# A ternary feed-forward kernel on eight cores: reordered queues, one packed small input, squares of h by fp32 matmuls

### What does this kernel compute?

```python
# x: 32 x 64 x 512; a subject number per batch; weights of 8 subjects, 64 x 64 each
y  = einsum('bct,bcd->bdt', x, weights[subjects]) + bias[subjects]
w1 = ternary(W_fc)                    # 2048 x 512
h  = square(relu(y @ w1.T))           # 2048 hidden columns
hn = h * rsqrt(mean(square(h)) + eps) # over the hidden columns
out = x + hn @ ternary(W_proj).T      # 512 x 2048

def ternary(w):                       # groups of 64 values of a row, in bf16
    scale = mean(abs(group))
    return clip(round(group / scale), -1, 1) * scale
```

### What was edited?

Three things are changed.

1. **Small inputs.** The subject matrices come inside `small`, which grows from 128 x 70 to 128 x 582 words. It is the first transfer of SP's queue, x the second; ScalarE issues none. The subject's axis is now innermost, so the reduction runs over neighbours.
2. **Orders.** VectorE's loop becomes a written list with `scale(c)` ahead of `half(c + 1)`. ScalarE's `hidden` is cut into its three pieces, which stand between widenings and signs of later chunks. TensorE's `squares` move behind the first projections, and the idle matmuls are 12, 4, 2, 4 and 4 in place of 8, 4 and 6. `w1t` and `w2t` become one ring of five buffers, `h` and its two parts get a place for each quad, and `absolute` has two buffers, not three.
3. **Squares.** `squares(q)` multiplies the fp32 `h` with itself, eight matmuls of 128 columns; it waits for `h`, not for the low part. The Gram matrix and its diagonal are half as wide. The factor 2 of the relu goes into the constant of the root.

```diff
-        w1t = sb("w1t", [P, W1_BUFS, QUAD], F32R)
-        w2t = sb("w2t", [P, NQ, QUAD], F32R)
+        wt = sb("wt", [P, W_BUFS, QUAD], F32R)
...
-            act.dma_start(cond_sb[0:C, :, :], cond).then_inc(cond_in, 16)
-            act.dma_start(cond_sb[C:P, :, :], cond).then_inc(cond_in, 16)
-            sign(0)
-
-            act.wait_ge(cond_step, 3)
+            act.wait_ge(dve_consts, 3)
+            act.wait_ge(cond_step, 6)
             for b in range(2):
...
+            sign(0)
             sign(1)
...
             sign(4)
-            hidden(0)
             widen(3)
             sign(5)
-            hidden(1)
+            relu(0)
+            square(0)
             widen(4)
             sign(6)
-            hidden(2)
+            high(0)
+            relu(1)
             widen(5)
             sign(7)
+            square(1)
+            high(1)
             widen(6)
-            hidden(3)
             sign(8)
+            relu(2)
+            square(2)
             widen(7)
             sign(9)
+            high(2)
+            relu(3)
             widen(8)
+            square(3)
+            high(3)
...
-            LOW_IN = {5: 0, 6: 1, 7: 2, 8: 3}
-            for c in range(2, NC):
-                mask(c)
-                if c in LOW_IN:
-                    low(LOW_IN[c])
-                if c + 1 < NC:
-                    absolute(c + 1)
-                if c < LAST:
-                    ternary(c)
-                    half(c + 1)
-                    scale(c)
...
+            absolute(5)
+            mask(4)
+            ternary(4)
+            scale(4)
+            half(5)
...
+            absolute(7)
+            mask(6)
+            ternary(6)
+            low(0)
+            scale(6)
+            half(7)
...
+                if j == 2:
+                    low(3)
...
-                pe.wait_ge(h_lo_ready, q + 1)
+                pe.wait_ge(h_ready, q + 1)
                 for j in range(4):
                     for m in range(MT):
...
-                        nc.tensor.matmul(gram_ps[:, m, :].rearrange("p (a n) -> p a n", a=2), of_j[:, 0, rows],
-                                         of_j[:, :, rows], start=(q == 0 and j == 0 and m == 0), stop=False,
-                                         skip_group_check=True)
-                        mm = nc.tensor.matmul(gram_ps[:, m, 0:P], of_j[:, 1, rows], of_j[:, 1, rows], start=False,
...
+                        of_rows = h[:, q, j, m * P:(m + 1) * P]
+                        mm = nc.tensor.matmul(gram_ps[:, m, :], of_rows, of_rows,
...
-            idle(6)
+            idle(2)
             means(2)
             first_product(0)
             means(3)
             first_product(1)
             first_product(2)
+            idle(4)
             means(4)
+            idle(4)
             first_product(3)
             means(5)
             first_product(4)
             means(6)
-            squares(0)
             first_product(5)
             means(7)
+            projection(6)
+            means(8)
+            squares(0)
+            projection(7)
+            means(9)
             squares(1)
-            means(8)
-            projection(6)
+            projection(8)
             squares(2)
-            means(9)
-            projection(7)
             squares(3)
-            projection(8)
```

More of the change, by code:

```diff
@@ L414, in _, with y_low @@
             half(1)
+            mask(1)
             absolute(2)
-            mask(1)
             ternary(1)
-            for bank in range(2):
+            scale(1)
+            def y_low(bank):
                 dve.wait_ge(y_hi_ready, bank + 1)
@@ L424, in _ @@
                                         ALU.subtract).then_inc(y_lo_ready, 1)
+            y_low(0)
             half(2)
-            scale(1)
-            LOW_IN = {5: 0, 6: 1, 7: 2, 8: 3}
-            for c in range(2, NC):
-                mask(c)
-                if c in LOW_IN:
-                    low(LOW_IN[c])
-                if c + 1 < NC:
-                    absolute(c + 1)
-                if c < LAST:
-                    ternary(c)
-                    half(c + 1)
-                    scale(c)
+            mask(2)
+            y_low(1)
+            ternary(2)
+            absolute(3)
+            scale(2)
+            half(3)
+            mask(3)
+            ternary(3)
+            absolute(4)
+            scale(3)
+            half(4)
+            absolute(5)
[3 more added lines that the diff above has]
+            half(5)
+            absolute(6)
+            mask(5)
+            ternary(5)
+            scale(5)
+            half(6)
+            absolute(7)
[4 more added lines that the diff above has]
+            half(7)
+            absolute(8)
+            mask(7)
+            ternary(7)
+            low(1)
+            scale(7)
+            half(8)
+            absolute(9)
+            mask(8)
+            ternary(8)
+            scale(8)
+            half(9)
+            low(2)
+            mask(9)
             for j in range(4):
@@ L508, in squares, with second_product @@
                 if q == NQ - 1:
                     mm.then_inc(gram_mm, 1)
-            def second_product(q, j):
-                pe.wait_ge(h_lo_ready, q + 1)
+            def second_product(c, j):
+                _, q, _, _ = CHUNKS[c]
                 for m in range(MT):
                     rows = slice(m * P, (m + 1) * P)
-                    for part_of_h in range(2):
-                        mm = nc.tensor.matmul(acc_ps[:, m, :], hh[:, q % HH_BUFS, j, part_of_h, rows],
-                                              w2t[:, q, j * 512:(j + 1) * 512],
-                                              start=(q == 0 and j == 0 and part_of_h == 0),
-                                              stop=(q == NQ - 1 and j == 3 and part_of_h == 1))
+                    for h_part in (h_hi, h_lo):
+                        mm = nc.tensor.matmul(acc_ps[:, m, :], h_part[:, q, j, rows],
+                                              final_of(c)[:, j * 512:(j + 1) * 512],
+                                              start=(q == 0 and j == 0 and h_part is h_hi),
+                                              stop=(q == NQ - 1 and j == 3 and h_part is h_lo))
@@ L534, in _ @@
             pe.wait_ge(dve_consts, 1)
-            idle(8)
+            idle(12)
             pe.wait_ge(bias_step, 4)
@@ L591, in build_program @@
         nc,
-        arg("small", [P, rows // P + rows // c + c], I32),
-        arg("cond_weights", [c, n_subj, c], F32),
+        arg("small", [P, rows // P + rows // c + c + c * n_subj], I32),
         arg("x", [rows, t], F32),
```

139 lines of the change are left out of this document (62 added, 77 removed).

### Where does the old version spend its time?

How to read it: one execution, slowest core, us unless ns; L and a number is a source line. 1 busy time by engine, 2 the same in 40 slices (tenths; PEclk the granted TensorE clock), 3 DMA queues, 4 the chain that set the end, 5 groups by cost and what they waited for, 6 DMA issues and landing times.

```text
span 91.9 us, 908 instructions; the slowest of 8 cores (88.7 to 92.0 us)
## 1 busy us (share of the span) xinstructions
PE 66.2 (72%) x330; PEld 52.3 (57%) x334; DVE 55.1 (60%) x88; ACT 44.4 (48%) x38; POOL 6.9 (7%) x18
## 2 busy tenths in 40 slices
PE   4998229974393099910999549991599999999940
PEld 1241129653290099800998449980277878988820
DVE  3920991497976930089702993069879719994060
ACT  1400152639489980199706992008999603720000
POOL 5991000000000000000000000000000000003000
PEclk9999999999999655999569985999555999999999
DMA  0589999999999700000000000000000000000006
GB/s 17 67 250 190 175 159 169 168 173 162 164 180 182 135 4 0 0 0 0 0 0 0 0 0 0 7 0 0 0 0 0 0 0 0 0 0 0 0 0 228
DMA packets 2307, 5.58 MB, mean 61 GB/s; under 512 B 384, under 2 KB 640, under 8 KB 2304
## 3 DMA queue, kind: packets, MB, share of 16 engines
q0 software_dynamic: 1440, 4.19, 28.0%
q1 hardware_dynamic: 704, 1.08, 4.1%
q10 hardware_dynamic: 160, 0.26, 1.3%
HBM read 9.21 MB, written 0.52 MB: 106 GB/s over the span
## 4 chain that ended last, share of the span: by engine, by line
PE 52%; ACT 16%; DVE 13%; DMA 9%; issue 6%; DVEq 1%; ACTq 1%
PE z_ps L491 21%; PE acc_ps L516 18%; DMA cond_sb<-cond_weights 9%; ACT w1t L248 7%; PE mean_ps L476 5%; PE z_ps L551 4%; ACT z_relu L254 3%; PE gram_ps L503 3%; DVE w_mask L336 3%; ACT h L260 2%; ACT hh L266 2%; DVE cond_sel L407 2%; DVE w_abs L322 2%; DVE cond_mul L402 1%; DVE hh L355 1%
## 5 line engine op out<-in xcount | busy, mean ns | idle before, releaser
L491 PE MATMUL z_ps<-y_hi,w1t 128*128 128x256 f32 x64 | 21.1, 351 | 12.4 <-ACT w1t L248 11.9
L491 PEld LDWEIGHTS z_ps<-y_hi,w1t 128*128 128x128 f32 x64 | 16.0, 250 | 14.1 <-ACT w1t L248 13.2
L328 DVE TENSOR_SCALAR w_half<-mean_ps 128x512 bf16<-128x512 f32 (+2 forms) x10 | 5.8, 584 | 24.1 <-PE mean_ps L476 24.1
L491 PE MATMUL z_ps<-y_lo,w1t 128*128 128x256 f32 x64 | 20.2, 337 | 0.0
L243 ACT ACTIVATE w_tern<-w_raw 128x2048 bf16<-128x2048 bf16 (+2 forms) x10 | 15.6, 1565 | 5.8 <-DMA w_raw<-w_all 5.7
L516 PE MATMUL acc_ps<-w2t,hh 128*128 128x512 f32 x64 | 17.7, 438 | 0.0
L491 PEld LDWEIGHTS z_ps<-y_lo,w1t 128*128 128x128 f32 x64 | 16.0, 250 | 0.0
L516 PEld LDWEIGHTS acc_ps<-w2t,hh 128*128 128x128 f32 x64 | 13.6, 214 | 3.4 <-issue 0.3
L476 PE MATMUL mean_ps<-w_abs,block_mean 128*128 128x512 bf16 (+2 forms) x36 | 8.8, 369 | 6.6 <-DVE w_abs L322 6.4
L248 ACT CAST w2t<-w_tern 128x2048 fp32r<-128x2048 bf16 x3 | 5.7, 1902 | 11.2 <-DVE w_tern L348 11.2
L336 DVE TENSOR_TENSOR w_mask<-w_abs,w_half 128x2048 bf16<-128x2048 bf16 (+2 forms) x10 | 10.1, 1007 | 0.0
(11 more groups left out here) (49 smaller groups left out, 58.5 us busy)
## 6 DMA issues: line engine op xcount, KB each, us to landing
w_raw<-w_all POOLq DMA_DIRECT2D x7, 512.0 KB, 18.8
x_sb<-x SPq DMA_DIRECT2D x1, 512.0 KB, 6.0
out<-x_sb SPq DMA_DIRECT2D x2, 256.0 KB, 2.1
cond_sb<-cond_weights ACTq DMA_DIRECT2D x2, 128.0 KB, 6.0
w_raw<-w_all POOLq DMA_DIRECT2D x2, 128.0 KB, 7.6
w_raw<-w_all POOLq DMA_DIRECT2D x1, 256.0 KB, 8.4
small_sb<-small SPq DMA_DIRECT2D x1, 35.0 KB, 2.0
```

The lines of the kernel that those rows point to most:

```text
L491: mm = nc.tensor.matmul(z_ps[:, q % 2, j * ROWS:(j + 1) * ROWS], fc_stationary(q, j, t), y[:, t, :], start=(t == 0 and y is y_hi), stop=(t ...
```

### How fast was the old version?

| | us |
|---|---|
| median of 3 runs | 94.07 (93.86 to 94.28) |
| the profiled execution | 93.95 |
| its span, slowest core (core 1) | 92.0 |
| spans of the 8 cores | 88.7 to 92.0 |
| TensorE matmuls busy | 66.2, 72% of the page's span |
| VectorE busy | 55.1, 60% |
| ScalarE busy | 44.4, 48% |

### Faster or slower?

Run time went down by 17.0%.

| | before | after |
|---|---|---|
| median, us | 94.17 (93.86 to 94.88, 4 runs) | 78.02 (77.83 to 78.48, 4 runs) |
| the profiled execution, us | 93.95 | 77.83 |
| its span, slowest core, us | 92.0 (core 1) | 75.9 (core 4) |
| TensorE, VectorE, ScalarE busy, share of the span | 72%, 60%, 48% | 81%, 72%, 58% |

After / before is 0.830, with an interval from 0.823 to 0.837. The forecast was 79.0, its range 76.2 to 83.0. Executions of these kernels fall into a faster and a slower state; medians are over all of them, ratios over those in the faster one, and the profiled execution of before is one of the slower, with a time like the median's.

The account below looks back on a forecast made before the run. Bound by a late start, a serial loop of product, mean, half, scale, hidden layer and widening, then TensorE alone: 92.0 - 1.5 - 2.1 - 15.7 + 4.4 = 77.1 us of span, plus 1.95 outside, 79.0 us; range 76.2 to 83.0.

Parts of the forecast that it names:

- Start, -1.5: Up to the product of x: packed input lands at 4.7 us, product starts at 12.4 instead of 13.88, 1.5 us gained.
- From the landing VectorE has the same small steps as before: ... 4.75 us: VectorE after the packed input lands: small steps 1.65, two products 1.30, reduction 1.80 us, done at 9.45.
- the line between a small and a large transfer of the rows: Packed input's transfer: straight line between 2.4 us (small) and 6.5 us (x) gives 4.6 us for 291 KB; 4.0 taken.
- the first hop: Ahead of chunk 3's product: scale 3 no longer behind half 4, so it starts at 31.1, not 33.25; 2.1 us gained.
- The three quads, 19.7 us: Middle, from chunk 3's product to the first with w2: 19.7 us in place of 35.3, 15.7 gained.
- ScalarE's 6.55 us is the longest: Middle, per chunk: ScalarE 6.55 us against VectorE 5.85, TensorE 4.5 and the loop 5.6, so ScalarE sets the pace.
- the loop over two chunks: Middle: mean, VectorE's steps, widening, product and next mean close over two chunks, 11.2 us in all, 5.6 per chunk.
- Tail, +4.4: From the first product with w2 to the first output: moved squares and mean 8 add 4.4 us.
- blocks 0 and 1 and a mean add 2 x 1.78 + 0.88: Tail: two blocks of squares moved out of the middle's waits, plus mean 8, lengthen it by 4.4 us.
- the rivals: Quads at half clock 84.9 (0.09), slow squares 86.0 (0.05), late input 81.5 (0.10), faster case 76.9 (0.09), serial hops 94.7 (0.03).
- better: Middle: ScalarE's pieces fit closer, cycle is VectorE's 5.85 us, 2.1 less, 76.9 us in all; chance 0.09.
- The signs named: New profile: landing 4 to 5.5, x's product 12.4, quads 6 to 7 apart, ScalarE nearly gapless, clock 1.00, blocks 1.8, tail 24 us.

### Why the prediction came out as it did

**Start, -1.5: measured -1.7, by luck, from three misses that nearly cancel.** The product of x starts at 12.15 instead of 13.88. "From the landing VectorE has the same small steps as before: ... 4.75 us" failed: from 4.02 to 7.80 it is 3.78, for the most part (0.67 of 0.97) because the table is now laid out so that the reduction reads neighbours (1.13 on the chain instead of 1.80); with the stride it took 1.78 again. The transfer took 3.27 us where I took 4.0, so it landed at 4.02 rather than 4.7; the line between a small and a large transfer of the rows overrated it, and why is not shown. By the fit of the Trainium skill for GpSimd's queue (DMA: Bandwidth & Descriptors, Anatomy of one DMA), 2.0 us and the bytes, the estimate was 2.7 us; the trace lies 0.6 above it and 0.7 below my choice. Against both gains, the bias products, idle matmuls and mean on TensorE took from 7.84 to 12.15, 4.3 us at half clock, beyond the end of the 2.0 to 4.0 that I gave, where I took the middle.

**From the product of x to the product of chunk 3: -2.1 for the first hop and nothing else; measured -2.3.** From 13.88 to 33.25 it was 19.37 us, from 12.15 to 29.25 it is 17.10. The hop itself, from the end of the first quad's product to the product of chunk 3, gave 1.9 (28.31 to 33.25 before, 26.25 to 29.25 after), the stretch ahead of it 0.3.

**The three quads, 19.7 us: measured 18.66.** The step that failed is "ScalarE's 6.55 us is the longest". Its pieces set the pace for one product only, that of chunk 4; ahead of the other two widenings it waits for VectorE, and the stretch holds three widenings and three signs but only two hidden layers, where the working counts three. What sets the pace otherwise is the loop over two chunks, which I named and priced at 11.2 us. It takes 11.94 (29.25 to 41.19) and 12.95 (34.96 to 47.91, with a low part of h in VectorE's piece), 6.0 to 6.5 us a quad. Of the 0.74 us that the first of these lies above 11.2, 0.45 are the product, priced at 3.64 and measured at 4.09. That the wrong limit, 6.55, lies only 0.33 above the 6.22 us a quad that came is luck. Two other terms were left out. Mean 8 ahead of the first product with w2 held up the kernel before by 2.9 us, which the text put down to the hops; and eight idle matmuls, which my working held to be of no account, keep the clock at full on the cores that would lose it, worth 2.3 us in the time.

**Tail, +4.4: measured +4.45 (23.98 against 19.53), by a reading that was half wrong, and so by luck.** The blocks of squares take 1.78 us, as worked out, and the form of them is free. The Trainium skill (FP8 and Floating Point Precision, TensorE Precision Notes) has four passes for true fp32, by which, with the prediction's count of columns, the sum would have been 1.7 higher; the run with the split form, 77.90 against 78.02, shows no loss. But "blocks 0 and 1 and a mean add 2 x 1.78 + 0.88" failed for the blocks, which hardly make the tail longer. TensorE is indeed busy for 23.76 of the 23.98 us; yet without these blocks the next products start only 0.36 and 0.08 us earlier. In the tail the products with w2 wait for a floor, a low part and a widening (from the mean's end at 59.08 to 61.08, for one), and the two blocks stand mostly in those waits. What runs beside nothing are blocks 2 and 3. So two limits lie within half a microsecond of each other here, TensorE's work, which the sum added up, and VectorE's way to the next weights, which it did not see.

**The sum.** 77.1 us of span was forecast and 75.9 measured: 0.2 less in the start, 0.2 in the first hop, 1.0 in the quads, and 0.2 more in the tail and behind it. None of the rivals came about. The nearest by size is "better" (76.9), but its cycle of VectorE alone, 5.85 us, is not what set the pace. The signs named came out for the landing (4.02, the near end of 4 to 5.5), the product of x (12.15 against 12.4), the distance of the quads in the mean (6.2; singly 5.7, 6.2 and 6.7), the clock, the blocks and the tail, and did not for a ScalarE without gaps.

### What carries over to other kernels?

When every hop of a pipeline waits for the end of the step before, look for all the serial ways through it, and move them together: here, in the distances where two ways lay beside each other, either old order alone kept over 10 us, and only both changed together brought it to 6. Look at each distance by itself, as the third one had another way. Price TensorE's clock with the order, since a wait that an order adds is paid twice, once as the wait and once in the slower product behind it; idle matmuls in a wait that stays are worth trying first, as they took 7.3 us from 93.6 with no change of order. And a sum of engine times bounds a cycle from below only: walk the loop over as many chunks as it closes over, and take the longer of the two.

### What was not expected of the hardware?

- After a wait of 2.0 us behind a mean, with a block of squares taken out of it, the clock fell to 0.69 over the next product (5.50 us instead of 3.91) on core 0; four other cores show 5.5 us as well, cores 2, 3 and 5 kept 3.9. Work that stands in a wait can be worth its time even if its result is not needed.
- Cores of one execution take different ways through the same front: after the change the clock from 6 to 14 us was 1.00 on core 2 and 0.50 from 10 to 14 on core 4, and their spans 72.5 and 75.9. The version with idle matmuls in the front's waits has all eight within 0.9 us in its profiled execution.
- A reduction over 8 fp32 values that lie 64 elements apart takes 1.78 us on the chain, over neighbours 1.13; two products of 512 fp32 elements a partition take 1.96 with a read at a stride of 8, 1.20 without.
- Eight pairs of a 256- and a 128-column matmul on split values and eight full fp32 ones of 128 columns take the same, 1.79 and 1.78 us.
